# Third sequence's attention brought forward, value products in one group, weight tiles narrowed in the routing stage

### What does this kernel compute?

```python
# x, ctx: (16 sequences, 128 tokens, 512)
x = x + L0_xattn(layernorm(x), ctx, ctx)      # sigmoid attention
x = x + L0_ffn(layernorm(x), ...)             # 32 routed experts, 8 of 64 choices per token
x = x + L1_xattn(layernorm(x), ctx, ctx)      # 16 heads of 32, causal softmax
x = x + L1_ffn(layernorm(x), w_gate_up, w_proj)

def L1_xattn(q, k, v):
    scores = where(causal, einsum('bhqd,bhkd->bhqk', qh, kh) / sqrt(32), -10000)
    return merge_heads(einsum('bhqk,bhkd->bhqd', softmax(scores), vh))

def ternary_quant(w):                         # groups of 64, in bfloat16
    w = w.astype(bfloat16); w_g = w.reshape(-1, 64)
    scale = clip(mean(abs(w_g), -1, keepdims=True), 1e-8, None)
    w_hat = (clip(round(w_g / scale), -1, 1) * scale).reshape(w.shape)
    return w + (w_hat - w)

def L1_ffn(x, w_gate_up, w_proj):             # w_gate_up (4096, 512), w_proj (512, 2048)
    gate, up = split(x @ ternary_quant(w_gate_up).T, 2)
    h = silu(gate) * up
    hn = h * rsqrt(mean(h * h, -1) + eps)
    return hn @ ternary_quant(w_proj).T
```

### What was edited?

- In the last stage, sequence 0's output is transposed into bank 3, sequence 1's into bank 2, and that of all later ones into bank 7. The first gate matmul stands at place 40 instead of 44, sequence 2 starts at place 28 instead of 32, and sequence 0's output is transposed two places later.
- The four transposes of a sequence's attention weights stand at places 8, 8, 10, 10 instead of 7, 8, 9, 10. The value products of one sequence stand together at place 12 instead of 9, 10, 11, 12 (for sequences 0 and 1: three of the four at 11, the last at 12); all four transposed blocks are kept, for which sequence 0 uses the upper half of the row buffer. 
- A pair's projection stands nine places behind its gates instead of eight, the results one place later. At each place, input transposes and output transposes change their order.
- The sums of squares of a pair's two tiles are added by VectorE at the end of each block, so that the mean takes two matmuls instead of four. Ten warming matmuls ahead of the first gate become four.
- The 32 gate and up weight tiles are loaded and narrowed to bfloat16 in the routing stage, two for each sequence, into a buffer that is kept; in the expert stage ScalarE makes absolute value and sign from it.

```diff
@@ -225,6 +225,8 @@
                 sp.dma_start(bias[:], bias_d.partition_broadcast(P)).then_inc(consts_in, 16)
+                for n in range(2):
+                    load_gate_tile(g, sp, n)
@@ -235,6 +237,9 @@
                         load_first(g, sp, UNROLL * p + i - 2)
+                    for n in (0, 1):
+                        if there(p, i + 1):
+                            load_gate_tile(g, sp, 2 * (UNROLL * p + i + 1) + n)
@@ -248,6 +253,9 @@
                 sp.dma_start(table_rows[:], g.slot_token.rearrange("(r p) o -> r (p o)", p=P)).then_inc(table_in, 16)
+                sp.wait_ge(g.narrowed, E)
+                for j in (0, 2):
+                    load_proj_tile(g, sp, 0, j)
                 sp.wait_ge(sums_set, 16 * 2 * B)
@@ -331,6 +339,10 @@
+                def narrow_tile(n):
+                    act.wait_ge(g.raw_in[n % RAW], 16 * (n // RAW + 1))
+                    nc.scalar.copy(g.wb_gate[:, n], g.raw[n % RAW][:]).then_inc(g.narrowed, 1)
+
                 def scale_places(p, j):
@@ -352,6 +364,8 @@
                     exponents(p, i)
+                    for n in (0, 1):
+                        narrow_tile(2 * (UNROLL * p + i) + n)
                     if there(p, i - 2):
@@ -633,6 +647,7 @@
     g.w_gu, g.w_dn, g.raw = four("w_gu", [P, g.NC, g.F2]), four("w_dn", [P, g.NI, g.D]), four("q_raw", [P, g.D])
+    g.wb_gate, g.narrowed = g.sb(own, "wb_gate", [P, g.E, g.D], BF16), g.sem("narrowed")
     g.w_gu_in, g.w_dn_in, g.raw_in = g.sems("w_gu_in", 4), g.sems("w_dn_in", 4), g.sems("q_raw_in", 4)
@@ -647,15 +662,19 @@
-def load_tile(g, sp, p, j, proj):
-
-    slot = 2 + (j % UNROLL) // 2 if proj else j % 2
-    if proj:
-        src = g.fpr_d.rearrange("(i r q) h -> i q r h", r=2, q=P)[(j % UNROLL) // 2][:, :, bass.ts(p + j // UNROLL, 2 * P)]
-        dst = g.raw[slot][:].rearrange("q (r h) -> q r h", r=2)
-    else:
-        src, dst = g.fgu_d[bass.ts(UNROLL * p + j, P), :], g.raw[slot][:]
-    sp.dma_start(dst, src).then_inc(g.raw_in[slot], 16)
+RAW = 4
+
+
+def load_proj_tile(g, sp, p, j):
+
+    slot = 2 + (j % UNROLL) // 2
+    src = g.fpr_d.rearrange("(i r q) h -> i q r h", r=2, q=P)[(j % UNROLL) // 2][:, :, bass.ts(p + j // UNROLL, 2 * P)]
+    sp.dma_start(g.raw[slot][:].rearrange("q (r h) -> q r h", r=2), src).then_inc(g.raw_in[slot], 16)
+
+
+def load_gate_tile(g, sp, n):
+    wait_from(sp, g.narrowed, n - RAW + 1)
+    sp.dma_start(g.raw[n % RAW][:], g.fgu_d[bass.ts(n, P), :]).then_inc(g.raw_in[n % RAW], 16)
@@ -665,10 +684,6 @@
         load_down(g, sp, 0, j)
-    elif j < 2:
-        load_tile(g, sp, 0, j, 0)
-    else:
-        load_tile(g, sp, 0, 2 * (j - 2), 1)
@@ -686,7 +701,7 @@
-    assert FT == E and g.HID == NROUND * 2 * P and D == 4 * P
+    assert FT == E == 2 * g.B and g.HID == NROUND * 2 * P and D == 4 * P
     g.gate_up_q = nc.dram_tensor("gate_up_q", (P, FT, NC, P), BF16, kind="Internal").ap()
@@ -707,7 +722,7 @@
         ident_b = g.ident_b
-        wb, size, sign = four("q_wb", [P, D], BF16), four("q_size", [P, D], BF16), four("q_sign", [P, D], BF16)
+        wb_proj, size, sign = two("q_wb", [P, D], BF16), four("q_size", [P, D], BF16), four("q_sign", [P, D], BF16)
         total, scale, least = sb("q_total", [P, NG]), sb("q_scale", [P, NG], BF16), sb("q_least", [P, NG])
@@ -748,6 +763,7 @@
                 self.slot = 2 + i // 2 if proj else i % 2
+                self.wb = wb_proj[i // 2][:] if proj else g.wb_gate[:, UNROLL * p + i]
                 self.use = p if proj else 2 * p + i // 2
@@ -773,10 +789,9 @@
-                    ahead = 4 if t.proj else 2
-                    if there(t.p, t.i + ahead):
+                    if t.proj and there(t.p, t.i + 4):
                         sp.wait_ge(wb_ready, t.number + 1)
-                        load_tile(g, sp, t.p, t.i + ahead, t.proj)
+                        load_proj_tile(g, sp, t.p, t.i + 4)
@@ -842,11 +857,13 @@
-                    act.wait_ge(raw_in[t.slot], 16 * (t.use + 1))
                     wait_from(act, out_ready, t.before)
-                    nc.scalar.copy(wb[t.slot][:], raw[t.slot][:])
-                    nc.scalar.activation(size[t.slot][:], raw[t.slot][:], ACT.Abs)
-                    nc.scalar.activation(sign[t.slot][:], raw[t.slot][:], ACT.Sign).then_inc(wb_ready, 1)
+                    if t.proj:
+                        act.wait_ge(raw_in[t.slot], 16 * (E // RAW + t.use + 1))
+                        nc.scalar.copy(t.wb, raw[t.slot][:])
+                    src = raw[t.slot][:] if t.proj else t.wb
+                    nc.scalar.activation(size[t.slot][:], src, ACT.Abs)
+                    nc.scalar.activation(sign[t.slot][:], src, ACT.Sign).then_inc(wb_ready, 1)
@@ -973,7 +990,7 @@
                 def quantise(t):
-                    w_, z, sg = wb[t.slot], size[t.slot], sign[t.slot]
+                    w_, z, sg = t.wb, size[t.slot], sign[t.slot]
                     dve.wait_ge(wb_ready, t.number + 1)
@@ -981,10 +998,10 @@
                     then(dve, nc.vector.tensor_tensor(step[:], step[:], sg[:], ALU.mult))
-                    then(dve, nc.vector.tensor_tensor(over[:], step[:], w_[:], ALU.subtract))
+                    then(dve, nc.vector.tensor_tensor(over[:], step[:], w_, ALU.subtract))
                     wait_from(dve, q_turned, t.before)
-                    nc.vector.tensor_tensor(out[t.slot][:], w_[:], over[:], ALU.add).then_inc(out_ready, 1)
+                    nc.vector.tensor_tensor(out[t.slot][:], w_, over[:], ALU.add).then_inc(out_ready, 1)
@@ -1009,10 +1026,10 @@
 PERIOD = 12
-EARLY = (10, 14, 32)
+EARLY = (10, 14, 28)
 FRONT = 21
 WIDEN = 20
-FIRST = 44
+FIRST = 40
 ROWS, CTXS, KEYS, XROWS = 4, 4, 2, 8
@@ -1030,7 +1047,8 @@
     PLACES = range(EARLY[0] - 5, FIRST + STEP * NB * NP + 12)
-    MEAN_AT, RESULTS_AT = 28, 30
+    MEAN_AT, RESULTS_AT = 28, 31
+    TURN_AT, PRODUCTS_AT = (8, 8, 10, 10), 12
     with ExitStack() as st:
@@ -1040,7 +1058,8 @@
         rows = [sb(f"rows_{s}", [P, D]) for s in range(ROWS)]
-        attT = [two(f"attT_{s}", [P, NC, P]) for s in range(2)]
+        attT_later = sb("attT", [P, RG, NC, P])
+        attT = [X[:, XROWS - RG:].rearrange("p r (c n) -> p r c n", c=NC), attT_later[:]]
         w_proj = sb("w_proj", [P, HT, D], F32R)
@@ -1071,7 +1090,6 @@
         queries_bank = [chunks(4 * s + 2) for s in range(2)]
-        xo_bank = [chunks(4 * s + 3) for s in range(2)]
@@ -1098,6 +1116,10 @@
+        def xo_bank(b):
+
+            return chunks((3, 2)[b] if b < 2 else 7)
+
         def start(b):
@@ -1128,6 +1150,10 @@
+        def tails_at(place, offset):
+
+            return [b for b in range(B) if late(b) + offset + 2 * (b == 0) == place]
+
         def front(b):
@@ -1143,6 +1169,8 @@
                 def load_rows(b):
+                    if b == XROWS - RG:
+                        sp.wait_ge(products_done[0], 1)
                     if b >= ROWS:
@@ -1154,7 +1182,7 @@
                         s, n = lane(b - CTXS)
-                        sp.wait_ge(products_done[s], RG * (n + 1))
+                        sp.wait_ge(products_done[s], n + 1)
                     sp.dma_start(ctx[b % CTXS][:], g.ctx_d[b]).then_inc(ctx_in[b % CTXS], 16)
@@ -1277,7 +1305,7 @@
                     s, n = lane(b)
-                    act.wait_ge(products_done[s], RG * (n + 1))
+                    act.wait_ge(products_done[s], n + 1)
                     if b:
@@ -1289,7 +1317,7 @@
                         act.wait_ge(up_done, NP * (n - 1))
-                    nc.scalar.copy(XT_hi[n % 2][:, :, cols], xo_bank[s]).then_inc(XT_hi_done[s], 1)
+                    nc.scalar.copy(XT_hi[n % 2][:, :, cols], xo_bank(b)).then_inc(XT_hi_done[s], 1)
@@ -1330,7 +1358,7 @@
                         keep_products(b)
-                    for b in lates_at(place, 22):
+                    for b in tails_at(place, 22):
                         keep_high(b)
@@ -1378,18 +1406,21 @@
-                def products(b, r):
+                def products(b, first, end):
                     s, n = lane(b)
                     pe.wait_ge(ctx_in[b % CTXS], 16 * (b // CTXS + 1))
-                    pe.wait_ge(attT_kept[s], RG * n + r + 1)
-                    means = sum(FIRST + MEAN_AT + STEP * NP * m < start(b) + 9 for m in range(NB))
-                    if r == 0 and means:
+                    pe.wait_ge(attT_kept[s], RG * n + end)
+                    means = sum(FIRST + MEAN_AT + STEP * NP * m < start(b) + PRODUCTS_AT for m in range(NB))
+                    if means:
                         pe.wait_ge(mean_ready, means)
-                    for c in range(NC):
-                        head = c * RG + r
-                        last = nc.tensor.matmul(outT_bank[s][c * HD:(c + 1) * HD, r, :], ctx[b % CTXS][:, head * HD:(head + 1) * HD],
-                                                attT[s][r % 2][:, c, :], start=True, stop=True)
-                    last.then_inc(products_done[s], 1)
+                    for r in range(first, end):
```

(67 more changed lines are left out.)

### What did one profiled run look like?

One profiled execution on the slowest core, in us unless ns is written; L12 is line 12 of the kernel. 1 busy time (PEld: TensorE's weight loads), 2 busy tenths in 40 slices (PEclk: granted clock), 3 DMA queues, 4 the chain that ended last, 5 costly groups with the idle time before them and its releaser, 6 DMA issues.

```text
span 997.3 us, 19719 instructions
## 1 busy us (share of the span) xinstructions
PE 903.6 (91%) x6657; PEld 729.0 (73%) x6657; DVE 712.3 (71%) x1634; ACT 526.9 (53%) x1335; POOL 285.7 (29%) x305
## 2 busy tenths in 40 slices
PE   7999896279899998998759999999999999999997
PEld 3455554267678776786648888888888888888996
DVE  3688887667897888875556778767678766677544
ACT  3455544446676667563646454565455565455222
POOL 1101101136776767664337210111100111110000
PEclk9999999589999999999978999999999999999999
DMA  3656672148999999993536002020030201000000
GB/s 130 214 198 228 214 217 91 49 135 265 311 327 267 336 286 335 319 262 51 190 107 231 24 1 85 22 86 22 2 107 2 85 22 34 32 1 23 1 23 21
DMA packets 89881, 133.57 MB, mean 134 GB/s; under 512 B 19542, under 2 KB 31894, under 8 KB 89776
## 3 DMA queue, kind: packets, MB, share of 16 engines
q1 hardware_dynamic: 74688, 121.35, 36.4%
q0 software_dynamic: 14336, 10.05, 5.0%
q10 hardware_dynamic: 752, 0.80, 0.2%
HBM read 112.39 MB, written 44.34 MB: 157 GB/s over the span
## 4 chain that ended last, share of the span: by engine, by line
PE 43%; DVE 5%; DVEq 1%; ACT 1%; issue 1%; DMA 0%; POOL 0%; ACTq 0%
PE psum L1414 22%; PE psum L1443 11%; PE psum L1378 2%; PE psum L1390 2%; PE psum L1368 2%; PE psum L1346 1%; PE psum L1450 1%; DVE att_neg_max L1524 1%; PE psum L1497 1%; PE psum L1400 1%; DVE d_h_lo L1586 1%; DVE o_stat L100 1%; DVE x_rows L1553 1%; DVEq L1552 1%; DVE x_rows L1604 0%
## 5 line engine op out<-in xcount | busy, mean ns | idle before, releaser
L917 PE MATMUL psum<-xT,w_gu 128*128 128x128 f32 x1216 | 146.3, 281 | 6.2 <-issue 4.6
L917 PEld LDWEIGHTS psum<-xT,w_gu 128*128 128x128 f32 x1216 | 141.9, 196 | 10.4 <-issue 10.1
L1414 PE MATMUL psum<-XT,w_gate 128*128 128x256 f32 x1024 | 137.9, 287 | 0.5
L1414 PE MATMUL psum<-XT,w_up 128*128 128x256 f32 x1024 | 135.6, 285 | 0.0
L1414 PEld LDWEIGHTS psum<-XT,w_gate 128*128 128x128 f32 x1024 | 127.0, 190 | 7.2 <-issue 2.6
L1298 ACT ACTIVATE d_gate<-psum 128x512 f32<-128x512 f32 x64 | 38.2, 597 | 172.6 <-PE psum L1414 164.0
L1414 PEld LDWEIGHTS psum<-XT,w_up 128*128 128x128 f32 x1024 | 126.9, 191 | 2.8 <-issue 2.8
L821 POOL DMA_INDIRECT sums<-y,token_of x64 | 106.1, 1658 | 67.4 <-ACT y L884 37.1
L1443 PE MATMUL psum<-w_proj,d_h_lo 128*128 128x512 f32 x256 | 103.7, 405 | 2.6 <-DVE d_h_lo L1586 1.9
L1443 PE MATMUL psum<-w_proj,d_h_hi 128*128 128x512 f32 x256 | 100.5, 393 | 0.0
L1570 DVE SCALAR_TENSOR_TENSOR d_gate<-d_gate,psum 128x512 f32<-128x512 f32 x64 | 43.7, 683 | 75.4 <-ACT d_gate L1298 75.2
(11 more groups left out here) (172 smaller groups left out, 1717.2 us busy)
## 6 DMA issues: line engine op xcount, KB each, us to landing
w_gu<-in_L_ffn_w_gate_up SPq DMA_DIRECT2D x32, 1024.0 KB, 8.7
w_dn<-in_L_ffn_w_down SPq DMA_DIRECT2D x32, 512.0 KB, 5.9
q_raw<-in_L_ffn_w_gate_up SPq DMA_DIRECT2D x32, 256.0 KB, 4.8
X<-in_x SPq DMA_DIRECT2D x16, 256.0 KB, 3.1
ctx<-in_ctx SPq DMA_DIRECT2D x16, 256.0 KB, 3.6
keys<-vT SPq DMA_DIRECT2D x16, 256.0 KB, 2.8
routed_input<-xr SPq DMA_DIRECT2D x16, 256.0 KB, 2.0
sums<-X SPq DMA_DIRECT2D x16, 256.0 KB, 2.5
```

What stands on the lines that cost most here:

```text
L917: last = nc.tensor.matmul(bank[:, f, n * P:(n + 1) * P], w_gu[j % 4][:, c, (f0 + f) * P:(f0 + f + 1) * P], xT[j % 2][:, c, n * P:(n + 1) * ...
L1414: last = nc.tensor.matmul(bank[:, j, :], w[:, PAIR * p + j, c, :], x[:, c, :], start=(c == 0 and k == 0), stop=(c == NC - 1 and k == 1))
```

### What were the times without the change?

| what | value |
|---|---|
| time, median of 3 (lowest to highest) | 1000.6 us (1000.28 to 1001.57) |
| the profiled execution's own time | 999.15 us |
| its span in the profile | 997.3 us |
| TensorE busy (PE) | 903.6 us, 91% |
| VectorE busy (DVE) | 712.3 us, 71% |
| ScalarE busy (ACT) | 526.9 us, 53% |
| GpSimd busy (POOL) | 285.7 us, 29% |
| ScalarE pass over 128x512 (L1298, mean of one) | 597 ns |
| routing, expert and last stage | about 0 to 205, 205 to 470, 470 to 997 us |

### What was predicted before the run?

TensorE was taken to bound the steady last stage, a latency chain its head. Terms: -11 (value products) - 3.5 (mean) - 8 (head) - 2 (warming) + 2 (routing) - 3 (expert) = -25.5 us, to 975 us; range 963 to 988.

### Did it help?

The kernel now needs 0.73% less time.

| | before | after |
|---|---|---|
| time, median of 4 (lowest to highest) | 1000.4 us (1000.21 to 1001.57) | 993.6 us (991.74 to 994.54) |
| profiled execution: time, span | 999.15, 997.3 us | 994.54, 992.8 us |
| TensorE busy | 903.6 us | 886.0 us |
| VectorE busy | 712.3 us | 718.9 us |
| ScalarE busy | 526.9 us | 532.5 us |

The ratio after to before is 0.9927, 95% interval 0.991 to 0.9944: the change gains 6.8 us. Forecast were 25.5 us with a range of 963 to 988 us. In the two profiled executions TensorE's busy time fell by 17.6 us, the span by 4.5 us: most of the work that was saved came back as waiting.

What follows compares the result with a forecast made beforehand.

Steps and rivals of the forecast that it cites:

- the projection one place later is worth nothing by itself: Last stage, steady part: moving the projection one place later gains nothing alone, since no wait of size precedes it.
- The merging: Last stage, steady part: one group of value products instead of four saves 0.8 us a sequence, 11 us for 14 sequences.
- each block's mean: Last stage: the mean's matmuls halve, 0.95 us becoming about half, 3.5 us saved over 8 blocks.
- The head: Last stage up to the first gate matmul: about 8 us from earlier scores, 2 us from six fewer warming matmuls.
- nearly all latency at half clock: Head, third sequence's scores to first gate matmul: 11.5 us bound by a chain, not an engine; about 8 us come off.
- The earlier stages: Routing stage loses 2 us to added loads and ScalarE copies; expert stage gains 3 us from fewer loads.
- The 7.9 MB of loads: Expert stage: taking these loads away opens at most 16 us, as TensorE is busy 204.09 of 220 us; 3 us taken.

### Why was the prediction wrong?

**The direction was right, the size was not.** Forecast were 975 us (963 to 988) and a gain of 25.5 us; measured were 993.6 us and 6.8 us, ratio 0.9927 (0.991 to 0.9944).

**Main cause: the saved TensorE time was given back by a wait for VectorE at each block's start.** The first gate matmul of a block needs the low half of the block's second sequence: the remainder that VectorE makes after ScalarE has rounded the normalised output. VectorE's list has copies of the next sequence's transposed attention ahead of that low half, and the last of them waits for transposes that TensorE makes just before the gates. Before, a projection of 1.84 us and a group of value products of 0.35 us stood between these transposes and the gates, and the low half was made under them. The change moves both away, so TensorE idles: 1.5 us in each of six blocks, 9.3 us. With only the low half put ahead of the copies in VectorE's list, this wait was zero and the kernel took 985.9 us instead of 993.6, which is inside the stated range.

**The step that failed: "the projection one place later is worth nothing by itself".** The prediction argued that no wait of size precedes the projection, 0.5 us in the trace. That shows what an earlier projection suffers from, not what it covers. Tried alone on the kernel before, the later projection made it 1010.1 us, 9.8 us slower, with 1.0 us of this wait in each of six blocks and 0.5 us of a wait for the gated product besides. The question should have been what each engine does under the 1.84 us of the projection; the low half ended only 0.75 us before the gates. The trace before held this number, and the prediction did not ask for it.

**The later projection is not bad in itself.** Put back to eight places in the changed kernel, it gave 991.1 us, a gain of only 2.5 us, since the projections then waited 7.1 us for the low halves of the gated product; with the low half ahead of the copies the two positions gave 986.5 and 985.9 us, no difference that the runs resolve. The cost lies in the later projection together with VectorE's order.

**The merging gave about what was forecast only together with the later projection.** Forecast were 0.8 us for each sequence's value products and some 0.43 us for each block's mean, 2.0 us a block. With the wait removed by VectorE's order, a block in the steady part took 58.0 us against 59.95 before, 1.95 us less (all six blocks 344.8 against 355.1 us, 1.7 us a block), with some 0.5 us a block of waiting for the gated product still in it. But the 1.95 us also hold the later projection: with it back at eight places, and the low half still ahead of the copies, a block took 58.9 us, 1.05 us less than before, as projections waited 7.0 us in all for the low halves of the gated product. No run has the merging alone. The mean fell from 0.81 to 0.36 us, start to start. The prediction took a product group at the 0.43 us that its row lists; to the start of what follows it is 0.35 us, 1.4 us for four, and the merged group has 1.01 us. So two sequences and a mean give 1.2 us by these rows; that the rest comes from fewer changes of work is likely and not shown. In the kernel after, none of this reached the end: 355.1 us became 354.0 us.

**The head was over-sized: 10 us forecast.** From the last stage's first addition to the first gate matmul, 49.8 us became 42.7, 7.1 us less. Moving the places alone was worth about 4.6 us of time (990.5 against 985.9 us, both with the low half ahead of the copies; 3.7 us by one profiled execution of each) where 8 were forecast. The scores of sequence 2 did come earlier, 508.15 instead of 517.23, but the first gates stand behind its last transpose, and that waits for ScalarE's exponents. The prediction called this stretch nearly all latency at half clock. From the scores to the gates TensorE was granted 0.57 of full speed before (517 to 529 us) and 0.87 in the kernel after (508 to 521 us), and the stretch still grew from 11.5 to 12.8 us, so the low clock was not what set its length. Sixteen exponents of ScalarE run one after another nearly to the end:

```profile
513.37 0.59 ACT L1320 CAST XT<-psum 128x512 fp32r<-128x512 f32 x1 [1.42 <-PE psum L1374]
513.85 0.41 ACT L1302 ACTIVATE att<-att,att_neg_max 128x128 f32<-128x128 f32 x1
...
519.63 0.39 ACT L1302 ACTIVATE att<-att,att_neg_max 128x128 f32<-128x128 f32 x1
```

From the scores to the first exponent pass now 5.7 us, where it was 3.3, as ScalarE also casts the outputs of sequences 0 and 1 in between. Part of the head's gain is displacement: the value products of sequence 2 now stand behind the first gates (1.01 us, where one group of 0.36 us stood there before).

**The first block gave 4.3 us back.** It took 59.0 us against 56.5, with one projection (1.84 us) fewer in it. The rows give, as an estimate: 0.65 us for the moved products; 1.4 us because the first gate matmuls took 3.71 us instead of 2.31, at a granted clock of 0.56 of full speed from 520 to 525 us, near the lower level of 1.2 GHz, after TensorE had been busy 2.4 of the 5 us before; 1.5 us for the wait at its end and 2.8 us for two waits for the gated product, less the 1.0 us that the kernel before waited for a low half and some 1.5 us of merging: 3.9 us. The kernel before with the later projection alone, nothing else changed, already gave 2.0 us back here (56.7 us, one projection fewer in it), so up to half of the 4.3 us may belong to the step that failed. The two waits for the gated product are as long with the head late, so they do not come from the earlier start. How much a different number of warming matmuls (on the identity, ahead of the first gate, only to keep TensorE busy) would change here was not tried.

**What was left when the wait was gone.** With the low half ahead of the copies the kernel gained 14.5 of the 25.5 us. In its one profiled execution, which gained 13.5 us, 3.4 us lack in the head (6.6 for 10), 5.3 us in the first block (3.3 us given back, the projection counted, where 2 us of merging were forecast) and 1.9 us in the six blocks after it (10.3 for 12.2); the rest lies ahead of the stage and behind these blocks.

**The earlier stages agree with the forecast, as far as their spread lets one say.** The first expert matmul stood 1.6 us later in the kernel after (205.6 against 204.0 us), but the kernel before with the later projection, whose earlier stages are unchanged, had it 1.3 us later as well, so the loss lies within the spread. The last stage's first addition came 0.7 us earlier; the forecast was 1 us. Over six traces of kernels with the new earlier stages it stood at 477.6 to 479.4 us, over two with the old ones at 478.9 and 480.0. The 7.9 MB of loads taken from the expert stage lowered its DMA share from 0.96 to about 0.9, and TensorE's time hardly moved.

The Trainium skill, in Perfetto Trace Analysis (Optimization Strategy), advises to look at the gaps of the engine that should be saturated and to find which semaphore ended them, and adds that a gap that repeats "can mean there isn't enough SBUF/PSUM for the next tile to be allocated". The first half leads straight to the cause here. The second names a possible cause that was not this gap's: it stood at the start of six blocks, 1.5 us long, and went with two entries of VectorE's list exchanged and no buffer added.

### What carries over to other kernels?

Before moving a piece of work in a list that one saturated engine follows, ask what the other engines finish under it, and how much time they have to spare there; the wait ahead of the moved piece tells nothing of that. Where a saved microsecond of the bound engine does not arrive at the end, look for a gap that repeats once a period, then at the helper's own order: an item whose input was ready may stand behind one that waits. Here the low half's input was ready 2.8 us before it ran, and VectorE was free for it 2.0 us before, of which it idled 0.8.

### What did the runs show of the hardware?

The fp32 value products of one sequence, 32 matmul instructions in the trace, take 1.01 us from start to next start in one group and 0.35 us for each of four groups of eight, so a lone group costs some 0.1 us more than its share of the merged one; the first 512-wide projection matmul behind a group of transposes took 0.31 us to the next start, one inside the group 0.23 us. Granted 0.56 of full speed, sixteen gate matmuls took 3.71 us; at full clock 2.15 to 2.18 us.
